# First loads on one queue in order of use, and warming matmuls that read one repeated column of zeros

**Profiler page.** One profiled execution on the slowest core, in us unless ns is written; L12 is line 12 of the kernel. 1 busy time (PEld: TensorE's weight loads), 2 busy tenths in 40 slices (PEclk: granted clock), 3 DMA queues, 4 the chain that ended last, 5 costly groups with the idle time before them and its releaser, 6 DMA issues.

```text
span 411.6 us, 5178 instructions
## 1 busy us (share of the span) xinstructions
PE 404.5 (98%) x1781; PEld 331.9 (81%) x1781; DVE 257.7 (63%) x411; ACT 200.7 (49%) x243; POOL 15.0 (4%) x24
## 2 busy tenths in 40 slices
PE   8999999999999999999999999999999999999994
PEld 6888888888888888888888888888888888888883
DVE  4988776368562876619665396644866368663364
ACT  5875654455444544445543455435654355344121
POOL 1005300000000000000000000000000000000000
PEclk9999999999999999999999999999999999999999
DMA  7997675348443584425844277441964339541000
GB/s 275 401 401 305 210 266 193 104 138 300 166 152 105 167 297 152 153 102 181 286 135 152 87 219 265 153 153 51 307 199 142 141 100 301 187 153 51 2 26 25
DMA packets 23033, 74.12 MB, mean 180 GB/s; under 512 B 2608, under 2 KB 4016, under 8 KB 23024
## 3 DMA queue, kind: packets, MB, share of 16 engines
q1 hardware_dynamic: 21888, 71.65, 51.1%
q0 software_dynamic: 560, 1.84, 1.3%
q10 hardware_dynamic: 576, 0.52, 0.4%
HBM read 71.90 MB, written 2.10 MB: 180 GB/s over the span
## 4 chain that ended last, share of the span: by engine, by line
PE 96%; DMA 1%; DVE 1%; ACTq 0%; ACT 0%; issue 0%; DVEq 0%
PE acc L310 28%; PE acc L311 27%; PE acc L312 27%; PE mlp L338 3%; PE mlp L336 3%; PE mlp L337 2%; DMA x_in<-x 1%; PE merged L338 1%; PE merged L336 1%; PE merged L337 1%; PE turned L351 1%; PE acc L323 1%; PE acc L326 1%; PE acc L330 1%; PE spare L365 0%; ACTq L204 0%
## 5 line engine op out<-in xcount | busy, mean ns | idle before, releaser
L310 PE MATMUL acc<-a_hi,x_hi 128*128 128x512 f32 x496 | 194.1, 391 | 0.0
L311 PE MATMUL acc<-a_hi,x_lo 128*128 128x512 f32 x496 | 193.6, 390 | 0.0
L312 PE MATMUL acc<-a_lo,x_hi 128*128 128x512 f32 x496 | 193.1, 389 | 0.0
L576 DVE TENSOR_TENSOR a_lo<-a_in,a_hi 128x1024 fp32r<-128x1024 f32 x124 | 151.8, 1236 | 58.8 <-ACT a_hi L458 57.3
L458 ACT CAST a_hi<-a_in 128x1024 fp32r<-128x1024 f32 x124 | 127.7, 1047 | 32.6 <-DMA a_in<-adj_t 27.8
L312 PEld LDWEIGHTS acc<-a_lo,x_hi 128*128 128x128 f32 x496 | 93.1, 188 | 20.0
L310 PEld LDWEIGHTS acc<-a_hi,x_hi 128*128 128x128 f32 x496 | 93.1, 188 | 19.8
L311 PEld LDWEIGHTS acc<-a_hi,x_lo 128*128 128x128 f32 x496 | 93.1, 188 | 19.7
L478 ACT ACTIVATE h<-mlp,params_sb 128x512 f32<-128x512 f32 x44 | 30.2, 687 | 87.7 <-PE mlp L338 87.7
L581 DVE CAST h_hi<-h 128x512 fp32r<-128x512 f32 x59 | 25.1, 426 | 60.5 <-ACT h L478 53.5
L585 DVE TENSOR_TENSOR h_lo<-h,h_hi 128x512 fp32r<-128x512 f32 x59 | 40.8, 692 | 2.0
(11 more groups left out here) (76 smaller groups left out, 169.1 us busy)
## 6 DMA issues: line engine op xcount, KB each, us to landing
a_in<-adj_t SPq DMA_DIRECT2D x124, 512.0 KB, 3.9
a_in<-adj_t SPq DMA_DIRECT2D x8, 256.0 KB, 5.6
out<-normed POOLq DMA_DIRECT2D x7, 256.0 KB, 3.5
x_sb<-x SPq DMA_DIRECT2D x6, 256.0 KB, 6.2
x_in<-x SPq DMA_DIRECT2D x6, 256.0 KB, 5.8
w_in<-wts SPq DMA_DIRECT2D x1, 512.0 KB, 7.5
x_sb<-x ACTq DMA_DIRECT2D x2, 128.0 KB, 4.6
x_in<-x ACTq DMA_DIRECT2D x2, 128.0 KB, 5.0
```

The costliest lines, as they stand in the source:

```text
L310: nc.tensor.matmul(acc[b][:, :], xh, ah, start=(t == 0), stop=False)
L311: nc.tensor.matmul(acc[b][:, :], xl, ah, start=False, stop=False)
L312: last = nc.tensor.matmul(acc[b][:, :], xh, al, start=False, stop=(t == T - 1))
L576: nc.vector.tensor_tensor(a_lo[:, s, :], a_in[:, g % LOADS, :], a_hi[:, s, :].bitcast(F32), ALU.subtract).then_inc(a_lo_ready, 1)
```

**Timings so far.**

| what | value |
|---|---|
| measured time, median of 3 runs | 413.61 us (413.04 to 414.23) |
| the profiled execution's own time | 413.28 us |
| its span in the profile | 411.6 us |
| TensorE matmul busy | 404.5 us (98%), 1781 matmuls |
| VectorE busy | 257.7 us (63%) |
| ScalarE busy | 200.7 us (49%) |
| GpSimd busy | 15.0 us (4%) |
| mean granted TensorE clock | 0.998 |
| moved by DMA | 74.12 MB, mean 180 GB/s |

**Computes.**

```python
def _cxin_conv(x, a, eps, W, b):
    ax = a @ x
    h = ax + (1.0 + eps[0]) * ax
    for i in range(3):
        h = jax.nn.relu(h @ W[i].T + b[i])
    return h
...
out1 = _cxin_conv(x1, G1, eps1, W1, b1)
out2 = _cxin_conv(x2, G2, eps2, W2, b2)
merged = jnp.concatenate((out1, out2), axis=1)
return merged @ Wm.T + bm
...
x = _layernorm(x + _L0_gnn_ref(x, L0_gnn_x2, adj, adj, ...), axis=-1)
```

**Patch.** The four first x loads move from ScalarE's queue to SyncE's, which now issues x1 piece 0, adjacency slot (0, 0), x2 piece 0, slot (0, 1), x1 piece 1, x2 piece 1, slots (1, 0) and (1, 1), and so on. ScalarE issues no loads. The cleared tile `zeros` shrinks from 128x512 to 128x128, and the warming matmuls read its first column 512 times over as their moving operand.

```diff
-        zeros = sb("zeros", [P, COLS], F32R)
+        zeros = sb("zeros", [P, P], F32R)
...
-            for g in range(GROUPS):
+            load_x(0, 0)
+            load_slot(0, 0)
+            load_x(0, 1)
+            load_slot(0, 1)
+            for g in range(1, GROUPS):
                 for k in x_pieces_from(g):
-                    if k >= 2:
-                        load_x(sp, k, 0)
-                        load_x(sp, k, 1)
+                    load_x(k, 0)
+                    load_x(k, 1)
...
-                nc.tensor.matmul(bank[:, :], zeros[:, 0:P], zeros[:, :], start=True, stop=True)
+                nc.tensor.matmul(bank[:, :], zeros[:, 0:P], zeros[:, 0:1].to_broadcast([P, COLS]), start=True, stop=True)
...
-            for k in range(2):
-                for b in range(2):
-                    load_x(act, k, b)
             slot_high(0, 0)
```

More of the change, by code:

```diff
@@ L198, in x_buffer @@
             return x2_in[:, (k % 2) * XCOLS:(k % 2 + 1) * XCOLS]
[L200 to L204, removed]
         def wait_x_high(engine, k, b):
@@ L225, in load_group, with load_x @@
                              adj_rows[bass.ds((c * GROUPS + g) * P, P), :]).then_inc(a_loaded[g % LOADS], 16)
+            def load_x(k, b):
+                if b == 1 and k >= SHORT:
+                    sp.wait_ge(x_lo_ready, 2 * (2 * (k - SHORT) + 1 if k < SHORT + 2 else k - 2) + 2)
+                sp.dma_start(x_buffer(k, b), x_rows[b][:, x_columns(k)]).then_inc(x_loaded[b][k], 16)
             def load_slot(g, u):
```

**After the run.** Run time stayed within half a per cent, up by 0.21%.

The changed kernel takes 414.56 us (median of 14 runs, 414.04 to 414.83); the kernel before, timed beside it, 413.62 us (14 runs, 413.04 to 414.23). The ratio is 1.0021 with a 95% interval of 1.0014 to 1.0029. It is slower, by 0.9 us, where 413.1 us was forecast. The profiled execution took 414.76 us, with a span of 413.1 us against 411.6 before.

What follows compares the result with a forecast made beforehand. TensorE was taken to bound the kernel, with 96% of the chain that ended last. Earlier operands and a fast pace from about 6.9 move the point at 10.58 to about 10.1: minus 0.5 us, so 413.1 us, range 412.3 to 413.9.

Steps and rivals of the forecast that it cites:

- the start: First ten microseconds on TensorE: the second slot of the second group moves from 10.58 to about 10.1, minus 0.5 us.
- The sum under it: First real matmul near 5.0, slow pace until about 6.9, four slow matmuls (about 1.8 us), 14 fast (3.2 us), no later waits.
- what is won at the start goes into the total one for one: Behind the first ten microseconds TensorE runs without gaps, so the start's minus 0.5 us reaches the total whole.
- such an early fast pace: At the start, the better case: matmuls fast from the first real one give another 0.9 us, 412.2 us.
- one queue in order of use only takes away rivalry: First loads: no second queue's rivalry, bytes in order of use, ScalarE free of four issues; late x2 piece before 7.
- The rival named in the forecast: At the warming: repeated column or longer gap leaves TensorE slow 3 us more, costing 1.6 us, 414.7; any slowdown given 0.08.

Runs made afterwards that it cites:

- the loads alone: The changed kernel with the old warming (128x512 cleared tile, no repeated column); 414.76 us, ratio 1.0029 (1.0017 to 1.0041) to the kernel before.

**Why the prediction was wrong.**

The forecast was 413.1 us, 0.5 us faster, with a range of 412.3 to 413.9; the time was 414.56 us, ratio 1.0021 (1.0014 to 1.0029). The size of the change lies within the 0.3% that was given a chance of 0.73, but on the other side of zero.

**The main cause.** SyncE has to issue four more small loads ahead of the adjacency of groups 1 to 4, and the adjacency falls behind. Group 4 is the first whose adjacency comes in one load. That load lands 1.54 us later: ScalarE starts to round it, to its high part, at 16.40 where it was 14.86. VectorE's low part comes after that. The slack at this point was 0.23 us, and TensorE idles 1.28 us before it starts group 4 at 18.76. From there to the end TensorE is as before. The span less the start of group 4's first matmul is 411.6 - 17.41 = 394.2 us before and 413.1 - 18.76 = 394.3 us after, and 393.9 to 394.4 us in all seven experiments. That one start sets the difference between the profiled executions, 1.5 us; the medians lie 0.9 us apart, and what makes up the rest of the gap between the two figures was not looked for. The changed loads with the old warming took 414.76 us; the changed kernel with the first two pieces of each x merged, two loads fewer for the same bytes on the same queue, took 413.66 us, ratio 1.0001 (0.9992 to 1.0010) to the kernel before.

**Right, in part by luck: the start.** The forecast had the second slot (half) of group 1 move from 10.58 to about 10.1 by earlier operands, at an unchanged moment of the fast pace. It moved to 10.11. The sum under it had a first real matmul near 5.0, four matmuls at the slow pace and 14 at the fast one; the trace has 4.70, six and twelve, and the two errors nearly cancel. The moment of the fast pace is not fixed either: with the same loads and the old warming the matmuls stood 0.23 us apart from the first real one at 5.00 on, and the slot came at 9.47. Where the moment did not move, in the kernels before and after, the matmuls that wait for nothing stand 0.43 us apart before 7 us and 0.23 us apart after 7.5. That is 1.2 and 2.2 of the 512 columns per ns: the level of 1.2 GHz, then that of 2.4 GHz. The granted clock is 1.00 in all these stretches and does not show the step. The Trainium skill, "TensorE: Matmul & The Clock Gate", section "Wait — 56ns, not 53.3ns?", gives 426.7 and 215.7 ns between starts for 512 columns. This trace agrees on the first; on the second it has 227 ns (1.36 us for six matmuls, from 14.69 to 16.05 in the kernel before), and the measurement decides.

**Wrong: that what is won at the start goes into the total one for one, since TensorE runs without gaps behind it.** No gap in the trace before does not mean that there is room. Group 4's low part was ready at 17.18 and used at 17.41. Of the 0.47 us won at 10.58, at most 0.23 us could have passed group 4, with its load no earlier than before. The changed loads with the old warming show it: TensorE was at the same slot 0.64 us sooner still, at 9.47, started group 4 at the same 18.76, and the kernel took 414.76 us. The forecast had priced such an early fast pace at another 0.9 us of gain; it gave none.

**Wrong: that one queue in order of use only takes away rivalry.** The sum counted ScalarE's four issues as work removed and left them out where they went. On SyncE each takes 0.48 us from one issue to the next, and the issue of group 2's first slot moved from 3.83 to 5.60. ScalarE had been issuing them while it had nothing else to do: its first rounding waited for its data in any case. Tiny loads of 128 bytes in those four places of the kernel before, with the x bytes left on ScalarE's queue, moved group 4's rounding from 14.86 to 15.79 and the time to 413.96 us, ratio 1.0017 (1.0007 to 1.0027). With the merged x loads, two tiny loads in the places left free made the time 414.08 us and the rounding 16.03, against 413.66 us and 15.34. So of the load's delay 0.93 of 1.54 us in the one pair, and 0.69 of 1.06 us in the other, are places of issue: six tenths or somewhat more. In time they are 0.40 of 0.94 us and 0.42 of 0.90 us by the medians. With nothing added, and SyncE only held until its slots of group 2 went out from 5.40 on, the rounding stood at 15.58, 0.72 us late; the time, 413.84 us, is not shown to differ from before. The Trainium skill, "DMA: Bandwidth & Descriptors", section "Issuing engines are not separate DMA queues", says that issuing from several engines saves only the sequencer's time, "which is usually small relative to the DMA itself". The trace fits the shared engines: one queue alone reaches 417 GB/s from 12 to 16 us, two queues together reached 364 to 382 from 4 to 10. That time is not small here: 0.48 us a place, where 128 KB take 0.33 us at 400 GB/s.

**The rival named in the forecast, that the warming on a repeated column or the gap behind it costs time, fell.** Its price, 414.7 us, lies near the measured time by chance. The new warming alone took 413.69 us, ratio 1.0005 (0.9996 to 1.0014). There it ended before the first operands came and left TensorE idle for 0.32 us, and group 4 started at 17.39, before at 17.41. In the changed kernel the first real matmul followed the warming without idle time. The price itself was somewhat high: 0.43 against 0.23 us between starts is 0.20 us per slow matmul, so seven cost 1.4 us and not 1.6.

**Open.** From 4 to 10 us the DMA engines stand at shares of 0.82 to 0.91 and move 259 to 292 GB/s, while loads issued well before are still under way: group 2's first slot, issued at 5.60, is rounded at 11.07. So a plain lack of issued work does not explain the low rate. The rest of the delay, 0.37 us of which fewer and larger x transfers took away, has no mechanism shown here. In the pair of runs that shows the 0.37 us SyncE issued as many loads at nearly the same times; the x bytes went in half as many transfers, with rows of 2 KB where they had 1 KB, and these two were not tried apart.

**What to carry to other kernels.**

Before an early gain is counted into the total, look for the next operand that arrives with little slack; here it was 0.23 us at group 4, with no idle time to point at it. Loads that an idle engine issues at the start cost nothing that could be seen there; on the queue that feeds the kernel each costs a place, 0.48 us here from 128 bytes to 256 KB, and is paid for by the loads behind it. If they must share a queue, make them fewer: with the first two pieces of each x in one load the kernel took 413.66 us, the time of the kernel before within 0.1%.

**What the runs showed of the hardware that was not expected.**

An issue on SyncE takes about the same time for 128 bytes (0.41 to 0.43 us) as for 128 or 256 KB (0.43 us).

From 8 to 10 us SyncE issued almost without a pause in four kernels, and the DMA engines' share was under 1 although loads issued before were still under way: in the changed kernel (0.87, 281 GB/s), with the loads alone (0.87, 267 GB/s), with four tiny loads (0.79, 269 GB/s) and with the merged loads and two tiny ones (0.80, 248 GB/s). In the kernel before, SyncE paused from 7.5 to 9 us, and the same stretch had 1.05 and 382 GB/s. Two queues ahead of it are not needed for that: with the merged loads, and with groups 1 to 3 loaded whole, all went over SyncE's queue, SyncE paused for 0.8 and 1.3 us before 9.5, and the share was 1.02 and 1.01 (353 and 347 GB/s). Steady issuing does not always go with a low share: from 4 us to 7.45 the kernel before issued as steadily, and had 1.00 from 4 to 6 us and 1.09 from 6 to 8. Nor does the share repeat well: with the loads alone it was 0.98 and 0.97 from 4 to 8 us, where the changed kernel, with SyncE's issues at the same times, had 0.82 and 0.91, and both had moved 2.97 MB at 12 us. No run tried the pause alone.
